# First layer's scan: seven of 16 states turned, the skip term and the other direction's y inside TensorE's sum

### What does this kernel compute?

```python
def step(h, inp):
    u_t, d_t, B_t, C_t = inp
    dA = jnp.exp(d_t[..., None] * A)
    h = dA * h + (d_t * u_t)[..., None] * B_t[:, :, None, :]
    return (h, jnp.einsum('bkdn,bkn->bkd', h, C_t))
...
return jnp.moveaxis(ys, 0, -1) + Dp[None, :, :, None] * u
...
y = out_y[:, 0] + inv_y[:, 0] + wh_y + invwh_y
```

### What was edited?

Turned states are 1, 3, 5, 8, 10, 12 and 14 of each 16 (before: 2, 5, 8, 11, 14); GpSimd's are 6 and 15 (before: 1, 7, 12); VectorE's are the other seven. The sum of y on TensorE begins with one more pair of matmuls: u by a diagonal of ds_sum, or the kept y by the identity. The copy of y is then a plain one, and ScalarE does it. The spreading of B for state 2 and the copy of v on ScalarE take another place in the order.

```diff
--- before.py
+++ after.py
@@ -197,7 +197,7 @@
     PE_TAPS = 4
     STATES = 4
     POOL_BUFS = 2
-    ON_TURN = (2, 5, 8, 11, 14)
+    ON_TURN = (1, 3, 5, 8, 10, 12, 14)
     TURNED = len(ON_TURN)
 
 
@@ -230,6 +230,7 @@
         dt_b = sb("dt_b", [C, DIRS])
         ds = sb("ds", [C, DIRS])
         ds_sum = sb("ds_sum", [C, 2])
+        ds_diag = sb("ds_diag", [C, C])
         a_neg = sb("a_neg", [C, DIRS * N])
         eps = sb("eps", [C, 1])
 
@@ -504,8 +505,8 @@
 
                         dve.wait_ge(st["bc_turned"], q + 1)
                         rows = turned_ps(q).rearrange("p j (c n) -> p j c n", n=2 * N)
-                        dve.tensor_copy(b_cols[:, q, :, :, :],
-                                        rows[:, :, :, ON_TURN[0]:ON_TURN[-1] + 1:ON_TURN[1] - ON_TURN[0]])\
+                        dve.tensor_copy(b_cols[:, q, :, :, 0:3], rows[:, :, :, ON_TURN[0]:ON_TURN[2] + 1:2])
+                        dve.tensor_copy(b_cols[:, q, :, :, 3:7], rows[:, :, :, ON_TURN[3]:ON_TURN[6] + 1:2])\
                            .then_inc(st["cols"], 1)
 
                     dve.memset(ln_pad[:, 0, :], 0.0)
@@ -655,13 +656,14 @@
                 "v_ready", "v_copied", "abs_done", "exp_done", "ln_done", "delta_done", "du_done",
                 "b_ready", "dbu_done", "dbu_pool_done", "da_done", "scan_done",
                 "carried", "prod_done", "y_done", "y_kept",
-                "du_turned", "du_t_kept", "dbu_t_done", "dbu_back"])
+                "du_turned", "du_t_kept", "dbu_t_done", "dbu_back", "skip_ready"])
             b_ps, da_ps, y_ps = banks[:, 0:2, :], [banks[:, 2:4, :], banks[:, 4:6, :]], banks[:, 6:8, :]
             split_loaded = [st["split_even"], st["split_odd"]]
             c_loaded = [st[f"c_{n}"] for n in range(C_BUFS)]
             b_loaded = [st[f"b_{n}"] for n in range(POOL_BUFS)]
             S = G * N
-            ON_POOL = (1, 7, 12)
+            ON_POOL = (6, 15)
+            ROW_LATER = 2
             ON_DVE = N - len(ON_POOL) - TURNED
             FETCH = 6
             V_AT = 1.5
@@ -688,7 +690,7 @@
             turn_until = [sum(1 for n in range(s + 1) if on_turn(n)) for s in range(S)]
             pool_until = [sum(1 for n in range(s + 1) if on_pool(n)) for s in range(S)]
             pool_steps = [s for s in range(S) if on_pool(s)]
-            turns = sorted([(s, "b", s) for s in dve_steps]
+            turns = sorted([(s + (0.25 if s % N == ROW_LATER else 0), "b", s) for s in dve_steps]
                            + [(N * g + V_AT, "v", g + 1) for g in range(G - 1)]
                            + [(N * g + L_AT, "l", g + 1) for g in range(G - 1)]
                            + [(N * g + T_AT, "t", g + 1) for g in range(-1, G - 1)])
@@ -708,6 +710,12 @@
 
             def ordered(x, g):
                 return x[:, ::-1] if pieces[g][0] >= 2 else x
+
+            def kept_y(g):
+                k, at = pieces[g]
+                return (y_row if k % 2 == 0 else y_col)[:, at:at + T]
+
+            SECOND = 2 * PIECES
 
             def decay_of(s):
                 return da_sb if on_turn(s) else flat(da_ps[s % 2])
@@ -820,14 +828,29 @@
                                 pe.wait_ge(split_loaded[n // N % 2], 48 * (n // N // 2 + 1))
                             spread_b(n)
 
+                    def begin_y(g):
+
+                        k = pieces[g][0]
+                        if g >= 1:
+                            pe.wait_ge(st["y_kept"], g)
+                        if k < 2:
+                            pe.wait_ge(st["skip_ready"], k + 1)
+                        for j in range(2):
+                            if k < 2:
+                                pe.matmul(y_ps[:, j, :], ds_diag[:, :], src(g, j * BANK, BANK),
+                                          start=True, stop=False)
+                            else:
+                                pe.matmul(y_ps[:, j, :], ident[:, :], kept_y(g)[:, half_of(j)],
+                                          start=True, stop=False)
+
                     def sum_y(s):
                         g, n = s // N, s % N
+                        if n == 0:
+                            begin_y(g)
                         pe.wait_ge(st["prod_done"], s + 1)
-                        if n == 0 and g >= 1:
-                            pe.wait_ge(st["y_kept"], g)
                         for j in range(2):
                             last = pe.matmul(y_ps[:, j, :], ident[:, :], prod[:, s % PROD_BUFS, half_of(j)],
-                                             start=(n == 0), stop=(n == N - 1))
+                                             start=False, stop=(n == N - 1))
                         last.then_inc(st["y_done"], 1)
 
                     delta_rows(0)
@@ -915,6 +938,16 @@
                         elif what == "t":
                             keep_du_t(n)
 
+                    def keep_y(g):
+                        act.wait_ge(st["y_done"], N * (g + 1))
+                        act.activation(kept_y(g), flat(y_ps), ACT.Copy).then_inc(st["y_kept"], 1)
+
+                    def skip_weights(k):
+                        if k == 1:
+                            act.wait_ge(st["y_done"], N * PIECES)
+                        act.activation(ds_diag[:, :], ident[:, :], ACT.Identity, scale=ds_sum[:, k:k + 1])\
+                           .then_inc(st["skip_ready"], 1)
+
                     act.preload_act_table_set(TABLES)
                     copy_v(0)
                     for f in (*soft, soft_ln):
@@ -922,6 +955,7 @@
                     decay(0)
                     for at in turns_between(-N, 1):
                         take(at)
+                    skip_weights(0)
                     for s in range(LEAD):
                         if on_turn(s):
                             times_b_t(s, 0)
@@ -929,19 +963,28 @@
                             times_b_t(s, 1)
                     for s in range(S):
                         g, n = s // N, s % N
+                        for at in turns_between(s + 1, s + 2):
+                            if turns[at][1] == "v":
+                                take(at)
                         if s + 1 < S:
                             decay(s + 1)
                         if s >= 1:
                             carry_on(s - 1)
                         for at in turns_between(s + 1, s + 2):
-                            take(at)
+                            if turns[at][1] != "v":
+                                take(at)
                         if s + LEAD - 1 < S and on_turn(s + LEAD - 1):
                             times_b_t(s + LEAD - 1, 1)
                         if s + LEAD < S and on_turn(s + LEAD):
                             times_b_t(s + LEAD, 0)
                         if g + 1 < G and 0 <= n - SOFT_AT < len(soft):
                             soft[n - SOFT_AT](g + 1)
+                        if n == KEEP_AT and g >= 1:
+                            keep_y(g - 1)
+                        if s == N * (SECOND - 1):
+                            skip_weights(1)
                     carry_on(S - 1)
+                    keep_y(G - 1)
 
                 @block.vector
                 def _(dve):
@@ -960,17 +1003,6 @@
                         dve.tensor_tensor(dbu_of(s), du[:, g % 2, :], flat(b_ps), ALU.mult)\
                            .then_inc(st["dbu_done"], 1)
 
-                    def keep_y(g):
-
-                        k, at = pieces[g]
-                        y = (y_row if k % 2 == 0 else y_col)[:, at:at + T]
-                        dve.wait_ge(st["y_done"], N * (g + 1))
-                        if k < 2:
-                            dve.scalar_tensor_tensor(y, src(g), ds_sum[:, k:k + 1], flat(y_ps), ALU.mult, ALU.add)\
-                               .then_inc(st["y_kept"], 1)
-                        else:
-                            dve.tensor_tensor(y, y, flat(y_ps), ALU.add).then_inc(st["y_kept"], 1)
-
                     soft_sum(0)
                     dve.wait_ge(st["delta_done"], 1)
                     dve.tensor_tensor(du[:, 0, :], delta[:, 0, :], src(0), ALU.mult).then_inc(st["du_done"], 1)
@@ -979,8 +1011,6 @@
                         g, n = s // N, s % N
                         if s + 1 < S and on_dve(s + 1):
                             times_b(s + 1)
-                        if n == KEEP_AT and g >= 1:
-                            keep_y(g - 1)
                         if g + 1 < G and n == SUM_AT:
                             soft_sum(g + 1)
                         dve.wait_ge(st["da_done"], s + 1)
@@ -1000,7 +1030,6 @@
                                                ordered(dbu_of(s), g),
                                                0.0 if first else carry[:, n:n + 1], ALU.mult, ALU.add)\
                            .then_inc(st["scan_done"], 1)
-                    keep_y(G - 1)
 
                 @block.gpsimd
                 def _(pool):
```

### What did one profiled run look like?

The page is one execution under the profiler, slowest core; times in us unless marked ns, Lnnn a source line. Parts: engine busy times, 40 slices in busy tenths (PEclk is TensorE's granted clock), DMA queues, the critical chain, the costliest instruction groups (busy, mean ns, idle before and its releaser), DMA issues. The chain is left out here.

```text
span 11643.2 us, 127487 instructions
## 1 busy us (share of the span) xinstructions
PE 9657.6 (83%) x40424; PEld 4934.7 (42%) x40424; DVE 8690.8 (75%) x6770; ACT 6247.6 (54%) x12085; POOL 7374.1 (63%) x3924
## 2 busy tenths in 40 slices
PE   7887887788788688788778878879898898969897
PEld 3443443343344244344334434424333333329897
DVE  5996997799699599699869969967576666761112
ACT  4775774676577477577557757757343333330000
POOL 3994994798599199499559949945454554630000
PEclk8998998999899799899889989989898989989998
DMA  3664663565466266466446646620323232320001
GB/s 118 213 214 142 216 214 128 181 215 193 163 216 208 103 216 213 145 213 213 150 157 213 215 142 215 212 87 27 91 78 102 81 98 81 98 89 2 2 2 59
DMA packets 519484, 1666.10 MB, mean 143 GB/s; under 512 B 72976, under 2 KB 110832, under 8 KB 517368
## 3 DMA queue, kind: packets, MB, share of 16 engines
q1 hardware_dynamic: 463448, 1505.83, 38.3%
q0 software_dynamic: 55296, 151.07, 4.4%
HBM read 1542.11 MB, written 114.31 MB: 142 GB/s over the span
## 5 line engine op out<-in xcount | busy, mean ns | idle before, releaser
L1025 POOL TENSOR_TENSOR s_prod<-s_hs,s_cs 128x1024 f32<-128x1024 f32 x2048 | 4775.2, 2364 | 227.6 <-PE p_banks L829 146.8
L829 PE MATMUL p_banks<-s_prod,s_ident 128*128 128x512 f32 x8192 | 3882.8, 611 | 6.8 <-POOL s_prod L1025 6.3
L829 PEld LDWEIGHTS p_banks<-s_prod,s_ident 128*128 128x128 f32 x8192 | 1555.1, 198 | 1539.6 <-issue 1432.3
L884 ACT ACTIVATE p_banks<-s_work,s_a_neg 128x1024 f32<-128x1024 f32 x1408 | 1563.6, 1110 | 908.8 <-DVE s_hs L999 897.4
L1949 POOL DMA_INDIRECT s_corners<-corner_table,s_index x1152 | 1178.6, 1023 | 956.4 <-POOLq L52 455.1
L999 DVE TENSOR_TENSOR_SCAN s_hs<-p_banks,s_carry,s_dbu 128x1024 f32<-128x1024 f32 x768 | 1778.7, 2333 | 0.0
L906 ACT ACTIVATE s_gate<-s_gate,s_b_cols 128x128 f32<-128x128 f32 x5120 | 1616.1, 386 | 0.3
L1017 POOL TENSOR_TENSOR s_dbu_pool<-s_dbu_pool,s_work 128x1024 f32<-128x1024 f32 x384 | 906.0, 2359 | 769.0 <-DVE s_work L976 769.0
L960 DVE TENSOR_TENSOR s_dbu<-s_work,p_banks 128x1024 f32<-128x1024 f32 x1024 | 1224.0, 1195 | 47.2 <-PE p_banks L771 46.4
L999 DVE TENSOR_TENSOR_SCAN s_hs<-s_gate,s_carry,p_banks 128x1024 f32<-128x1024 f32 x480 | 1123.1, 2340 | 34.9 <-issue 29.0
L771 PE MATMUL p_banks<-s_split,s_select 96*128 96x512 bf16 x2048 | 651.1, 401 | 559.7 <-DVE s_work L950 479.8
(11 more groups left out here) (271 smaller groups left out, 12399.0 us busy)
## 6 DMA issues: line engine op xcount, KB each, us to landing
s_cs<-bc_rows SPq DMA_DIRECT2D x2048, 512.0 KB, 4.4
s_dbu_pool<-bc_rows SPq DMA_DIRECT2D x384, 512.0 KB
s_split<-bc_parts SPq DMA_DIRECT2D x384, 64.0 KB, 3.5
s_x<-x_after_layer SPq DMA_DIRECT2D x48, 512.0 KB, 5.9
s_corners<-corner_table,s_index POOLq DMA_INDIRECT x1152
corner_table<-s_corners SPq DMA_DIRECT2D x8, 2178.0 KB
s_u<-x SPq DMA_DIRECT2D x32, 512.0 KB, 6.1
gate_kept<-s_gate SPq DMA_DIRECT2D x32, 512.0 KB, 2.6
```

The lines of the kernel that those rows point to most:

```text
L829: last = pe.matmul(y_ps[:, j, :], ident[:, :], prod[:, s % PROD_BUFS, half_of(j)], start=(n == 0), stop=(n == N - 1))
L884: act.activation(decay_of(s), delta[:, g % 2, :], ACT.Exp, scale=a_neg[:, k * N + n:k * N + n + 1]).then_inc(st["da_done"], 1)
L1025: pool.tensor_tensor(prod[:, s % PROD_BUFS, :], hs[:, s % STATES, :], cs[:, s % C_BUFS, :], ALU.mult)\
```

### How fast was the old version?

| | before |
|---|---|
| time, median of 3 | 11636.84 us (11629.08 to 11640.93) |
| the profiled execution: its time / its span | 11644.83 / 11643.2 us |
| VectorE / GpSimd / ScalarE / TensorE matmul busy, whole span | 8690.8 / 7374.1 / 6247.6 / 9657.6 us |
| scans on VectorE (L999), mean of one | 2.33 us |
| copy of y (L969 with the skip term / L972) , mean of one | 1.26 / 1.19 us |
| granted TensorE clock, mean | 0.917 |

### Did it help?

The edit cost 1.2% of the run time.

The changed kernel took 11,773.7 us (11,771.8 to 11,775.7), against 11,638.9 us before: a ratio of 1.0116, 95% interval 1.0103 to 1.0129. It is 135 us slower.

A forecast was written before the change was run, and what follows sets the result against it. VectorE, with GpSimd close behind, was taken to bound the scan stages; 2.3 us saved a piece less 0.6 lost in collisions, 1.7 x 128 = 218 us gained, made 11,420 us, between 11,330 and 11,540 us.

The forecast's parts named there:

- What limits the stage: Scan stages: VectorE limits, 594.30 of 600 us busy; a piece of about 47.7 us falls with VectorE and GpSimd to about 45.3 us.
- What VectorE saves: Each piece: one B multiplication and the copy of y, 1.195 us each, leave VectorE; with overlap about 2.3 us saved.
- What is lost in collisions: Each piece: y copied later and GpSimd's longer wait for PE's sum lose 0.6 of the 2.3 us saved.
- What the new matmuls on PE cost: PE, each piece: beginning the sum of y costs one state's sum, 1.9 us, within about 3.4 us of added work.
- The way to the other side: ScalarE's crowded copies and PE's wait for y hold scans up; 3 us a piece lost, 11,727 us; chance of slower 0.09.
- Engines with room: ScalarE and PE take the added work, from 36 to 42 and 41 to 44 us a piece.

### Why was the prediction wrong?

The changed kernel is slower because PE spreads B too late at two of 16 states. VectorE's wait for it grew by 390 us, more than the 251 us of work that VectorE was spared. Just over half of that wait hangs on TensorE's granted clock, which is at half while PE hands over y.

- **What limits the stage (right before, wrong after).** VectorE was the limit, as read: 594 of 600 us busy. The step from there, that the piece would follow VectorE's and GpSimd's work down to about 45.3 us, failed: after the change no engine was full, VectorE had 557 of 600 us, and a piece took 48.6 us.
- **What VectorE saves (size a little off).** Forecast were 2.3 us a piece, 294 us in all; its busy time fell by 251 us, 2.0 a piece.
- **What is lost in collisions (the step that failed).** The prediction let "0.6 us of the 2.3" be lost. VectorE's wait until PE had spread B grew from 46 to 436 us, by 3.0 us a piece, and that is the measured outcome: 390 us of waits against 251 us saved, 139 us, against 135 us measured. There are two such waits in each piece: 1.2 to 1.4 us at state 2 and 1.2 to 2.8 us at state 9. The wait that the prediction expected to grow, GpSimd's for PE's sum, did (147 to 419 us), but GpSimd had the room for it.
- **What the new matmuls on PE cost (mis-sized).** The pair was put at one state's sum, 1.9 us, by a row whose mean is mostly at full clock. It took 2.9 to 3.6 us, because PE stands still just before it, for ScalarE's copy of y, and its granted clock falls from 1.00 to 0.50 there; the three sums behind it took up to 6.4 us, against 5.2 at the full clock. This is the main cause: with the same change, and PE kept busy through that wait by repeating a spreading that it has done anyway, the kernel took 11,584 us, 189 us less than the changed kernel and 54 us less than the kernel before. The pair then took 1.7 us, the wait at state 9 was gone, and VectorE waited 201 us less for B. With the new pair taken out altogether, and PE's wait and the low clock left in, the kernel took 11,643.8 us in one run, 130 us less, and 0.7 to 1.1 us of the wait at state 9 were left. The change did not lower the clock on the whole (mean 0.917 before, 0.919 after); it moved the low stretch to where VectorE waits for PE.
- **The other half, at state 2.** That the two more turned states alone overload the engines falls for state 9 and stands in part for state 2. With the seven turned states and the new order kept, and y copied by VectorE as before, the kernel took 11,669.8 us, 31 us over the kernel before. The waits at state 9 were gone, the granted clock was 1.00, and a wait of 1.8 to 2.0 us for B was left at state 2 in each piece, 231 us more in all than before. Whether the turned states or the new order make it was not separated. The y change with the old five turned states took 11,682.5 us, 44 us over. Neither half is a gain by itself, and together they lose more than the sum. A likely reason, not tested, is that the hand-over of y falls on a PE that turns two more states back.
- **The way to the other side.** The prediction named it: copies crowded on ScalarE and PE waiting for the copy of y. It gave it 3 us a piece and 11,727 us, and too small a chance. The 3 us match the 3.0 us measured, but in part by luck: what it left out is the clock, and over half of the wait went when the clock was held. The ScalarE half of it is real too: with B of state 2 spread one state's sum earlier, the kernel took 11,729.8 us, 44 us less than the changed kernel, where 128 waits of 1.3 us would have given 164, since VectorE's wait for ScalarE's logarithm (a step towards the next piece's delta) rose from 112 to 239 us. With this and the filling matmuls together the kernel took 11,686.7 us, 102 us more than with the filling alone. The new order may have a part in ScalarE's lateness, which was not tested: ScalarE now stands still for 191 us in all (1.5 us a piece) before the copy of v, until PE has made v, against 42 us before.
- **"Engines with room".** Busy shares of 76% (ScalarE) and 86% (PE) were read as room. The added work was sized well: forecast were 42 and 44 us a piece, the trace has 41 and 44. In a loop in which PE and ScalarE feed VectorE step by step, the room that counts is that between the end of the feeding instruction and the scan that needs it, and at states 2 and 9 there was none.

The Trainium skill, page "TensorE: Matmul & The Clock Gate", section "HAM oscillation — how this bites in real kernels", describes a kernel whose PE waits between groups of matmuls, is throttled again in each wait, and begins each group at the low clock. This case's trace agrees for the wait for the copy of y: granted clock 1.00, then 0.50 behind it, with a median of 1,061 ns for the pair's matmuls over all pieces, and 1.00 in the stretch and 592 ns once the wait was filled. It does not show this for each wait: behind a standstill of 1.5 us earlier in the same piece the granted clock was 1.00.

What stays open: how much of the remaining wait at state 2 (about 1.3 us a piece) could be had if ScalarE's work were spread otherwise, and what the kernel before would gain if its own wait of PE were filled. Neither was tried. For the second there is a bound: VectorE was idle for 5.7 of 600 us there, so by this stretch alone, some 1% of the scan stages' 6,100 us, or about 58 us, as an estimate.

### What carries over to other kernels?

When the work of the limiting engine shrinks, read for each feeder the time between its last instruction and the one that needs it, not its busy share; moved work eats that slack first. Look at what PE does right ahead of new matmuls: behind a wait they may run at half the granted clock, and cost nearly twice what the mean of their kind says. The mean clock of the kernel does not show this: here it was the same before and after. And before taking a wait away, look at who is just hidden behind it.

### What did the runs show of the hardware?

- Harmless repeated matmuls can pay: ten more 96x512 bf16 matmuls in each of 120 pieces (PE busy in the stretch 544 to 560 us) made the kernel 189 us faster, by holding the granted clock at 1.00 instead of 0.96.
- Behind PE's standstill for the copy of y (1.4 to 1.6 us) the granted clock was at 0.50 in every one of the 12 pieces from 1200 to 1800 us, in three of them for nearly 7 us and in nine for half as long. Behind a standstill of 1.5 us some 9 us earlier in the piece shown it was 1.00.
- The kernel with y on VectorE again had PE busy for less of the stretch than the changed kernel (510 us against 544) and yet the higher granted clock (1.00 against 0.96).
- A 128x512 f32 matmul record of 592 ns at the full clock became 1,034 ns in the mean in the pair behind the wait, where the clock is low for most of its time.
